# Ids of eight fields spread over the partitions by DMA, and the twelfth product in parts of 256 columns

### What does this kernel compute?

```python
e = stack([tbl_f[ids[:, f]] for f in range(26)], axis=1)        # tables of 1000 to 125000 rows
all_emb = concatenate([r_bottom_output[:, None, :], e], axis=1)  # 512 x 27 x 128
gram = einsum('bfd,bgd->bfg', all_emb, all_emb)
z = gram[:, triu_i, triu_j]                                      # 351 pairs
h = concatenate([z, r_bottom_output], axis=1)                    # 512 x 479
h = maximum(h @ W_top1 + b_top1, 0)                              # 512
h = maximum(h @ W_top2 + b_top2, 0)                              # 256
y = h @ W_top3                                                   # 512 x 1
```

### Which lines change?

Four fields are still spread by matmul, without the subtraction. The ids of all twelve, as 16-bit floats, are also stored to a scratch in DRAM, and those of the other eight are loaded back with every partition reading the same rows, in two DMAs of four fields. These stand ahead of the load of the bottom input and of the later ids on SyncE's queue. The compare is now with a per-partition column of row numbers instead of a constant. The twelfth product is done for the first 256 samples ahead of tile 0's pair products, and for the other 256 in parts later. Some steps of tiles 0 to 3 change places, the first layer of tile 3 takes its first chunk for all four outputs at once, and the last copy goes from ScalarE to VectorE. The diff, cut to its core:

```diff
+FIRST = 2 * P
...
-SPREAD_FIRST = 7
-SPREAD_AGAIN = [0, 1, 3, 4, 7]
+SPREADS = 4
+ROW_LOADS = [range(4, 8), range(8, 12)]
...
     steps = [("warm", 0), ("bcast", 0), ("warm", 1)] + \
         [("ids", 0), ("onehot", 0, 0), ("prepare", 0, 0), ("onehot", 0, 1), ("prepare", 0, 1)] + \
-        [("ids", n) for n in range(1, 5)] + [("prepare", 1)] + [("ids", n) for n in range(5, SPREAD_FIRST)] + \
-        passes(range(0, 4), 0, [1, 2, 3, 4]) + passes(range(0, 4), 1) + \
-        passes(range(4, 8), 0, [5, 6]) + passes(range(4, 8), 1) + [("bcast", n) for n in range(7, 11)]
-
-    between = {0: [("ids", 7), ("ids", 8)], 1: [("ids", 9), ("ids", 10), ("bottom", 0), ("bottom_out", 0)],
-               2: [("bcast", 11), ("ids", 11), ("turn", 0, 0)], 3: [("turn", 0, 1)],
+        [("ids", 1), ("prepare", 1), ("ids", 2), ("ids", 3)] + \
+        passes(range(0, 4), 0, [1, 2, 3]) + passes(range(0, 4), 1) + \
+        passes(range(4, 8), 0) + passes(range(4, 8), 1)
+
+    between = {1: [("bottom", 0), ("bottom_out", 0)], 2: [("turn", 0, 0)], 3: [("turn", 0, 1)],
...
-        ("first", 0), ("first_out", 0), ("late", 0), ("gram", 0, 0), ("gram", 0, 1), ("late", 1), ("turn", 1, 3),
-        ("base", 0, 1), ("gram", 0, 2), ("turn", 2, 0), ("gram", 0, 3), ("relayout", 0), ("pack", 0), ("late", 2),
-        ("late", 3), ("product_out", NH - 1), ("base", 0, 0), ("pairs", 0, 0), ("turn", 2, 1), ("pairs", 0, 1),
-        ("gram", 1, 0), ("gram", 1, 1), ("layer1", 0, 0), ("layer1", 0, 1), ("gram", 1, 2), ("turn", 2, 2),
-        ("turn", 2, 3), ("gram", 1, 3), ("relayout", 1), ("pack", 1), ("layer2", 0), ("sum", 0), ("pairs", 1, 0),
-        ("gram", 2, 0), ("pairs", 1, 1), ("base", 1, 0), ("layer1", 1, 0), ("turn", 3, 0), ("gram", 2, 1),
-        ("base", 1, 1), ("gram", 2, 2), ("turn", 3, 1), ("layer1", 1, 1), ("gram", 2, 3), ("relayout", 2),
-        ("pack", 2), ("layer2", 1), ("sum", 1), ("turn", 3, 2), ("base", 2, 1), ("turn", 3, 3), ("pairs", 2, 0),
+        ("first", 0), ("first_out", 0), ("base", 0, 1), ("gram", 0, 0), ("gram", 0, 1), ("late", 0), ("turn", 1, 3),
+        ("turn", 2, 0), ("base", 0, 0), ("gram", 0, 2), ("gram", 0, 3), ("relayout", 0), ("pack", 0), ("late", 1),
+        ("late", 2), ("late", 3), ("product_out", NH - 1), ("pairs", 0, 0), ("turn", 2, 1), ("pairs", 0, 1),
+        ("gram", 1, 0), ("gram", 1, 1), ("layer1", 0, 0), ("layer1", 0, 1), ("gram", 1, 2), ("gram", 1, 3),
+        ("relayout", 1), ("pack", 1), ("layer2", 0), ("sum", 0), ("turn", 2, 2), ("base", 1, 1), ("pairs", 1, 0),
+        ("base", 1, 0), ("pairs", 1, 1), ("turn", 2, 3), ("layer1", 1, 0), ("gram", 2, 0), ("gram", 2, 1),
+        ("turn", 3, 0), ("gram", 2, 2), ("turn", 3, 1), ("layer1", 1, 1), ("gram", 2, 3), ("relayout", 2),
+        ("pack", 2), ("layer2", 1), ("sum", 1), ("turn", 3, 2), ("base", 2, 1), ("pairs", 2, 0), ("turn", 3, 3),
         ("base", 2, 0), ("turn", 3, 4), ("pairs", 2, 1), ("gram", 3, 0), ("layer1", 2, 0), ("layer1", 2, 1),
         ("gram", 3, 1), ("gram", 3, 2), ("gram", 3, 3), ("relayout", 3), ("pack", 3), ("layer2", 2), ("sum", 2),
-        ("pairs", 3, 0), ("base", 3, 0), ("base", 3, 1), ("pairs", 3, 1), ("base", 3, 2), ("layer1", 3, 0),
+        ("base", 3, 0), ("pairs", 3, 0), ("base", 3, 1), ("pairs", 3, 1), ("base", 3, 2), ("layer1", 3, 0),
         ("layer1", 3, 1), ("layer2", 3), ("sum", 3), ("dot", 3)]
...
+        ids_dram = nc.dram_tensor("ids_f16_dram", (NH, B), F16).ap()
...
+        def layer1_outputs(t, half, part):
+
+            if t == TILES - 1 and part == 0:
+                return range(N1) if half == 0 else ()
+            return (2 * half, 2 * half + 1)
+
-            return gps[:, 1, 0, 0:P]
+            return gps[:, 1, 0, 0:FIRST]
 
         def product_columns(n):
 
-            return slice(P if n == NH - 1 else 0, B)
+            return slice(FIRST if n == NH - 1 else 0, B)
...
+            return (mps[:, 0, :], mps[:, 1, :], gps[:, 0, 1, :], gps[:, 1, 1, :])[n]
...
                 if n == 2:
+                    sp.wait_ge(ids_row_ready, 1)
+                    sp.dma_start(ids_dram, ids_row[0:NH, :]).then_inc(ids_out, 16)
+                    sp.wait_ge(ids_out, 16)
+                    for i, rows in enumerate(ROW_LOADS):
+                        sp.dma_start(ids_all[:, rows[0]:rows[-1] + 1, :],
+                                     ids_dram[rows[0]:rows[-1] + 1, :].partition_broadcast(P)
+                                     ).then_inc(ids_all_in[i], 16)
                     sp.dma_start(bottom[:, :, :], x["r_bottom_output"].rearrange("(t p) d -> p t d", p=P)
                                  ).then_inc(bottom_in, 16)
...
-            nc.gpsimd.iota(minus_row[:, :], [[1, 1]], base=0, channel_multiplier=-OH_J,
-                           allow_small_or_imprecise_dtypes=True).then_inc(minus_row_ready, 1)
+            nc.gpsimd.iota(row_ids[:, :], [[1, OH_J]], base=0, channel_multiplier=OH_J,
+                           allow_small_or_imprecise_dtypes=True).then_inc(row_ids_ready, 1)
...
-                    nc.scalar.activation(ids_rel[:, t, :], spread_bank(t), ACT.Identity,
-                                         bias=minus_row[:, 0:1]).then_inc(ids_ready, 1)
+                    nc.scalar.activation(ids_all[:, t, :], spread_bank(t), ACT.Identity).then_inc(ids_ready, 1)
...
-                    nc.scalar.copy(feat[:, 0:P, NH], first_bank()).then_inc(first_out, 1)
+                    for tile in range(FIRST // P):
+                        cols = slice(tile * P, (tile + 1) * P)
+                        nc.scalar.copy(feat[:, cols, NH], first_bank()[:, cols]).then_inc(first_out, 1)
...
-                    dve.wait_ge(ids_ready, t + 1)
+                    if t < SPREADS:
+                        dve.wait_ge(ids_ready, t + 1)
+                    else:
+                        dve.wait_ge(ids_all_in[[t in rows for rows in ROW_LOADS].index(True)], 16)
                     for j in chunks_of(step):
 
                         if t >= 1 and j < OH_J - 1:
                             dve.wait_ge(onehot_used, (t - 1) * (OH_J - 1) + j + 1)
                         elif t >= 1:
                             dve.wait_ge(product_done, t)
-                        nc.vector.tensor_scalar(onehot[0:OH_P, j, :], ids_rel[0:OH_P, t, :], float(j), None,
+                        nc.vector.tensor_scalar(onehot[0:OH_P, j, :], ids_all[0:OH_P, t, :], row_ids[0:OH_P, j:j + 1], None,
...
+                elif kind == "dot":
+
+                    dve.wait_ge(dot_done, 1)
+                    nc.vector.tensor_copy(y[:, :].rearrange("o (r s) -> o s r", s=QUADS),
+                                          turn[0:1, turn_bank(step), 0:P].rearrange("o (s r) -> o s r", s=QUADS)
+                                          ).then_inc(turn_free[turn_bank(step)], 1)
...
-                    if t >= SPREAD_FIRST:
-
-                        pe.wait_ge(ids_ready, SPREAD_AGAIN[t - SPREAD_FIRST] + 1)
...
-                    pe.wait_ge(ids_ready, SPREAD_FIRST)
...
-                                                  onehot[0:OH_P, j, 0:P], start=(j == 0 and part == 0),
+                                                  onehot[0:OH_P, j, 0:FIRST], start=(j == 0 and part == 0),
...
-                        pe.wait_ge(first_out, 1)
-                    if piece == 0 and t == 1:
+                    if piece == 0 and t < 2:
+
+                        pe.wait_ge(first_out, t + 1)
+                    if piece == PIECES // 2 and t == 1:
 
...
-                    turn_result_read(("pairs", t, 0))
                     for part in range(len(PAIR_CHUNKS)):
-                        if part == 1:
-                            turn_result_read(("pairs", t, 1))
-                        for m in (2 * step[2], 2 * step[2] + 1):
+                        turn_result_read(("pairs", t, part))
+                        for m in layer1_outputs(t, step[2], part):
                             for c in PAIR_CHUNKS[part]:
```

More of the change, by code:

```diff
@@ L151, in dlrm_tower @@
         pick = sb("pick", [P, NH], F16)
-        ids_rel = sb("ids_rel", [P, NH, B], F16)
+        ids_all = sb("ids_all", [P, NH, B], F16)
         emb = sb("emb", [P, EMB_BUFS, NG, D])
@@ L160, in dlrm_tower @@
         onehot = sb("onehot", [P, OH_J, B], F32R)
-        minus_row = sb("minus_row", [P, 1])
+        row_ids = sb("row_ids", [P, OH_J])
         row_copy = sb("row_copy", [P, 1])
@@ L188, in dlrm_tower @@
         ids_in = sem("ids_in")
+        ids_out = sem("ids_out")
         ids_row_zero = sem("ids_row_zero")
@@ L195, in dlrm_tower @@
         gathered = [[sem(f"gathered{t}_{g}") for g in range(len(GROUPS[t]))] for t in range(TILES)]
-        minus_row_ready = sem("minus_row_ready")
+        row_ids_ready = sem("row_ids_ready")
+        ids_all_in = [sem(f"ids_all_in{i}") for i in range(len(ROW_LOADS))]
         ident_zero = sem("ident_zero")
@@ L365, in _ @@
             act.dma_start(ids_int[:, :], x["ids_by_slot"]).then_inc(ids_in, 16)
-            act.wait_ge(minus_row_ready, 1)
```

(6 more changed lines are left out.)

### Where does the old version spend its time?

One profiled execution on the slowest core, in us unless ns is written; L12 is line 12 of the kernel. 1 busy time (PEld: TensorE's weight loads), 2 busy tenths in 40 slices (PEclk: granted clock), 3 DMA queues, 4 the chain that ended last, 5 costly groups with the idle time before them and its releaser, 6 DMA issues.

```text
span 112.5 us, 3460 instructions
## 1 busy us (share of the span) xinstructions
PE 99.3 (88%) x1505; PEld 83.5 (74%) x1505; DVE 63.7 (57%) x149; ACT 49.8 (44%) x78; POOL 62.7 (56%) x63
## 2 busy tenths in 40 slices
PE   4999999999999999999999999997029999379980
PEld 4856787888888888889899798896029879268950
DVE  2196999999999999999005302920000850229220
ACT  5489979965764674455114623312002252002220
POOL 2777778777778778877777777777700000000000
PEclk9999999999999999999999999999955899999998
DMA  2899997754674789991222222129930000000100
GB/s 50 256 258 212 259 227 207 227 143 134 214 204 82 216 226 253 234 250 50 55 67 52 52 58 63 48 53 51 41 22 32 6 0 6 0 6 0 6 0 0
DMA packets 6905, 12.15 MB, mean 108 GB/s; under 512 B 2722, under 2 KB 4003, under 8 KB 6890
## 3 DMA queue, kind: packets, MB, share of 16 engines
q1 hardware_dynamic: 5074, 8.24, 27.7%
q0 software_dynamic: 1792, 3.67, 18.7%
q10 hardware_dynamic: 24, 0.02, 0.1%
HBM read 11.93 MB, written 0.00 MB: 106 GB/s over the span
## 4 chain that ended last, share of the span: by engine, by line
PE 80%; DMA 9%; issue 4%; POOL 3%; ACT 1%; DVE 0%; POOLq 0%
PE gps L592 32%; DMA emb<-in_tbl_dram,idx 9%; PE gps L650 8%; PE mps L693 8%; PE turn L627 6%; PE gps L572 4%; PE turn L542 3%; PE mps L705 3%; PE gps L617 3%; POOL emb L358 3%; PE gps L693 2%; PE mps L672 2%; PE gps L715 2%; PE gps L607 2%; PE turn L682 1%
## 5 line engine op out<-in xcount | busy, mean ns | idle before, releaser
L358 POOL DMA_INDIRECT emb<-in_tbl_dram,idx x56 | 62.0, 1107 | 18.1 <-issue 16.5
L468 DVE TENSOR_SCALAR onehot<-ids_rel 125x512 fp32r<-125x512 f16 x96 | 34.5, 427 | 2.3 <-ACT ids_rel L384 2.3
L592 PE MATMUL gps<-onehot,table_hi 125*128 125x512 f32 x80 | 32.0, 400 | 0.0
L592 PE MATMUL gps<-onehot,table_lo 125*128 125x512 f32 x80 | 31.2, 391 | 0.0
L403 ACT COPY feat<-gps 128x512 f32<-128x512 f32 (+1 forms) x12 | 13.3, 1112 | 12.6 <-PE gps L592 12.6
L408 ACT COPY feat<-turn 128x512 f32<-128x512 f32 (+3 forms) x17 | 10.8, 645 | 16.0 <-PE turn L627 16.0
L592 PEld LDWEIGHTS gps<-onehot,table_hi 125*128 125x128 f32 x80 | 15.0, 188 | 3.1
L592 PEld LDWEIGHTS gps<-onehot,table_lo 125*128 125x128 f32 x80 | 15.1, 188 | 2.9
L650 PE MATMUL gps<-feat 128*27 128x27 f32 x1024 | 13.2, 195 | 2.7 <-issue 2.3
L650 PEld LDWEIGHTS gps<-feat 128*27 128x27 f32 x1024 | 11.1, 106 | 5.5 <-issue 4.2
L457 DVE TENSOR_TENSOR table_lo<-table,table_hi 125x1024 fp32r<-125x1024 f32 (+1 forms) x12 | 14.0, 1166 | 0.9 <-ACT table_hi L395 0.9
(11 more groups left out here) (66 smaller groups left out, 90.7 us busy)
## 6 DMA issues: line engine op xcount, KB each, us to landing
table<-in_tbl_dram SPq DMA_DIRECT2D x12, 448.0 KB
emb<-in_tbl_dram,idx POOLq DMA_INDIRECT x56, 4.5
w<-in_W_pairs_dram SPq DMA_DIRECT2D x1, 702.0 KB
table<-in_tbl_dram SPq DMA_DIRECT2D x12, 52.0 KB
w<-in_W_top_dram SPq DMA_DIRECT2D x1, 512.0 KB
bottom<-in_r_bottom_output_dram SPq DMA_DIRECT2D x1, 256.0 KB, 7.7
w<-in_W_bottom_dram SPq DMA_DIRECT2D x1, 256.0 KB
w_rows<-in_W_row_dram SPq DMA_DIRECT2D x1, 128.0 KB
```

The costliest lines, as they stand in the source:

```text
L358: nc.gpsimd.indirect_dma_start(emb[:, t % EMB_BUFS, m - NH - 1, :], None, x[f"tbl_{f}"], bass.IndirectOffsetOnAxis(ap=idx[:, t, f:f + 1].b ...
L468: nc.vector.tensor_scalar(onehot[0:OH_P, j, :], ids_rel[0:OH_P, t, :], float(j), None, ALU.is_equal).then_inc(onehot_ready, 1)
L592: mm = nc.tensor.matmul(product_bank(t), (table_hi, table_lo)[part][0:OH_P, t % SPLIT_BUFS, j * D:(j + 1) * D], onehot[0:OH_P, j, :], star ...
```

### What were the times without the change?

| what | value |
|---|---|
| time, median of 3 runs | 115.58 us (114.66 to 117.43) |
| profiled execution: time, span | 114.66 us, 112.5 us |
| busy in the span: PE, weight loads | 99.3 us (88%), 83.5 us |
| busy: DVE, ACT, POOL | 63.7 us, 49.8 us, 62.7 us |
| mean granted clock of TensorE | 0.967 |
| moved by DMA | 12.15 MB, mean 108 GB/s |

### What was expected?

TensorE was taken to bound the kernel to about 73 us, then the gathers. Most early effects end in idle time before 83.64 us; the new order's 0.3 to 0.8 us gain leaves 114.9 us, from 115.58; range 112.2 to 118.6.

### Faster or slower?

Change in run time: +12.3%.

The changed kernel takes 132.35 us (median of 12 runs, 128.38 to 135.3) against 116.95 us (12 runs, 114.46 to 119.46): 1.123 times the time before, 95% interval 1.106 to 1.141. It is slower, by 15.4 us between the medians and by 13.9 us between the shortest runs.

A forecast was written before the change was run, and what follows sets the result against it.

The forecast's parts named there:

- The compare with a per-partition operand costs what it did.: VectorE's one-hot compares: reading a per-partition operand instead of a constant was taken to add no time.
- GpSimd's chain of gathers is not shortened, so most of the change ends in idle time.: Before 83.64 us: with the gathers' chain not shortened, most of the early gain or loss ends in TensorE's idle time.
- The strongest way to be slower: the compare gets slower by 0.1 us or more each and paces the products, 121 us.: VectorE's 96 compares lose their fast rate, 0.1 us or more each, giving 121 us; slower by over 2% had chance 0.25.
- The id loads delay the bottom input by 2 to 3 us, and TensorE is 0 to 1 us later by 25 us.: At the bottom input's transposes or table 3: store and 1.05 MB of loads cause a 2 to 3 us wait.
- The 4 us for the round trip of the store ahead of the loads: Early, ahead of the id loads: the ids' store to DRAM was estimated at some 4 us for its round trip.
- The new order gains 0.3 to 0.8 us.: Behind the idle time: tile 1's pairs before the wait and tile 3's first layer-1 parts earlier gain 0.3 to 0.8 us.
- Something that is not volume occupies the DMA engines, perhaps the small stores.: From 73.24 to 83.64 us: DMA engines 0.75 busy for only 44 GB/s, perhaps from small stores of tile 0's output.

### Why was the prediction wrong?

The forecast was a kernel that takes about as long as before, 114.9 us; it takes 15.4 us more than before. The main cause is the form of the compare. With a per-partition operand in SBUF in place of a constant, and nothing else changed, the kernel took 132.43 us against 115.89; the full change took 132.35. GpSimd's 56 gathers were busy for 81.0 us in that kernel and 77.5 us in the changed one, against 62.0 before, and the last of them started 15.5 us later in the changed kernel (96.2 us, 80.7 before). The end hangs on that last gather: with the small stores of the output moved to the end, which takes the stall out of both kernels, the last step came 18.8 us after the last gather's start in the kernel before and 17.6 us after it in the changed one, and the two kernels still differed by 15.5 us. The operand is not quite the only cause, and the costs do not add up: with the compare put back to a constant and all else of the change kept, the kernel took 120.61 us. The operand is thus worth 16.5 us by itself and 11.7 us beside the other parts.

- *The compare with a per-partition operand costs what it did.* This step failed. On VectorE itself the cost is small, 475 ns against 414 in the median and 0.41 us against 0.36 from one to the next. The price is paid on another engine: while such compares run back to back, a gather instruction takes 1.3 to 4.8 us, where it mostly takes 1.09 us, and 1.9 us at most, beside compares with a constant, and 0.94 us beside an idle VectorE.
- *GpSimd's chain of gathers is not shortened, so most of the change ends in idle time.* This step failed too. The chain was taken as fixed, and nothing kept it from getting longer: it grew by 15.5 us, and it was the chain that set the end.
- *The strongest way to be slower: the compare gets slower by 0.1 us or more each and paces the products, 121 us.* Right instruction, wrong mechanism. The compares come 0.05 us further apart, and the pace is a small part of the cost: with a ninth compare with a constant for each field VectorE needs 4.26 us for a field, where the changed kernel needs 4.30 us and the kernel before 3.94 us, and that kernel took 118.0 us against 115.89. From 24.7 to 52 us it ran 20 gathers, the kernel before 18 and the changed kernel 12. With the operand in every second compare the last gather started 8.5 us late and the time was 119.02 against 114.69 us.
- *The id loads delay the bottom input by 2 to 3 us, and TensorE is 0 to 1 us later by 25 us.* The wait was as forecast, 2.8 us (1.2 us with the compare put back). The 4 us for the round trip of the store ahead of the loads had no row behind it; SyncE waited 6.7 us for it, and TensorE was about 2 us late when it turned the first gathered rows (22.2 against 20.0 us). This is not the main loss.
- *The new order gains 0.3 to 0.8 us.* No gain was seen. All of the change but the compare cost 4.7 us (120.61 against 115.89). Pair products and turns that used to run before the stall near 80 us run behind it: from the end of the stall to layer 2 of tile 1 it was 7.1 us instead of 4.5. What of this is the order's and what the id loads' was not measured apart.
- *Something that is not volume occupies the DMA engines, perhaps the small stores.* This held. With the three stores moved to the end the stretch from 76 to 84 us has TensorE busy for 7.77 of 8.00 us and the DMA engines 0.21 busy, where they were 0.86 to 1.17 busy from 76 to 82 us before.

The Trainium skill, "SBUF — State Buffer", section "SBUF: two separate sides", says that VectorE and GpSimd share one pair of SBUF ports, that an instruction of GpSimd, or one of VectorE in a two-port mode or with two inputs in SBUF, takes the pair for its whole length, and that the other engine is blocked meanwhile. The traces agree in direction: gathers take 0.94 us beside an idle VectorE and 1.09 us beside its compares with a constant. But one instruction of VectorE is a compare of 0.41 us or a split of 1.21 us, and in the changed kernel the gather of 4.00 us from 39.76 to 43.76 us sat out a series of eight compares. So the hold that was measured is longer than any one instruction. Whether every compare of the series takes the ports anew before GpSimd gets to them, and what the operand has to do with it, no run here shows.

### What carries over to other kernels?

When GpSimd issues indirect gathers that set the end, price an edit of VectorE's instructions by what it does to the gathers' durations, not only by VectorE's own time; look at the gathers' durations beside each form of instruction first. A constant in the instruction is worth keeping in a long series of compares, even at the price of a subtraction on ScalarE: with that subtraction the gathers were busy for 61.7 us, and with the operand for 77.5. And do not take a new order of work around a stall as free: all of the change but the compare cost 4.7 us, and the trace has that loss behind the stall.

### What did the runs show of the hardware?

- From 24.7 to 52 us VectorE was busy all the time in the kernel before and in the changed one. Beside its compares with a constant GpSimd ran 18 gathers of 128 rows in 22.12 us, each of 1.08 to 1.90 us. Beside its compares with a per-partition operand it ran 12 in 23.95 us, each of 1.28 to 4.79 us. VectorE's busy share says nothing of it.
- A store of 128 times 4 bytes to the output costs far more than its 512 bytes. Issued at the end, three such stores and one of 512 bytes from one partition took from 100.6 us to the end of the span at 110.5 us; the one from one partition alone kept SyncE waiting for 2.0 us at the end of the kernel before. Issued in mid-kernel at 73.3 us, the first small store was followed by 5.6 us in which TensorE waited for gathers, and from 78 to 82 us by DMA engines 0.86 to 1.17 busy at 31 to 43 GB/s. That share is not volume: without the store the gathers moved 54 GB/s at a share of 0.21. That it counts packets that wait is my reading. The Trainium skill, "DMA: Bandwidth & Descriptors", section "Specifications", gives 512 bytes as the least transfer for full rate and a read-modify-write below it, which bears on 4-byte pieces; whether that is what takes the time no run here shows.
- The stall cost TensorE its clock as well. After it had stood idle from 78 us in the kernel before, the granted clock was 0.50 (1.2 GHz) from 82 to 88 us, and twelve products took 2.56 us where they took 1.34 us at full clock (2.4 GHz) in the kernel with the stores at the end.
- TensorE stood for 6.0 us in the middle of a run of pair products, for nothing that the profile shows (from 89.7 us, 3.7 us after the changed kernel's first small store). With the stores at the end its waits of that kind come to 1.2 us in all, the longest 0.9 us. Gathers that wait are not needed for it: with the ninth compare it stood for 2.9 us in the middle of twelve products, from 82.60 us, 5.4 us after the first small store (77.18 us), when the last gather had been issued at 78.34 us and the DMA engines were 0.04 busy. The profile has a DMA queue named "instruction" (12 packets, 0.20 MB). That TensorE's own instructions wait there behind the store is my guess; it was not tried.
